# A tower of 16 sequences on one core: the token product of 13 sequences as five products of mixed terms, with the stages reordered

**Trace summary.** The page is one execution under the profiler, slowest core; times in us unless marked ns, Lnnn a source line. Parts: engine busy times, 40 slices in busy tenths (PEclk is TensorE's granted clock), DMA queues, the critical chain, the costliest instruction groups (busy, mean ns, idle before and its releaser), DMA issues.

```text
span 634.0 us, 10961 instructions
## 1 busy us (share of the span) xinstructions
PE 616.9 (97%) x4288; PEld 611.0 (96%) x4288; DVE 477.3 (75%) x1072; ACT 435.0 (69%) x639; POOL 145.5 (23%) x147
## 2 busy tenths in 40 slices
PE   9999899999999999999999999999999999999885
PEld 9898799999999999999999999999999999999785
DVE  5875876787858778785877868587786868778774
ACT  5687765949678494866849586694958769495843
POOL 5313213031131302213030221304013130400230
PEclk9998899999999999999999999999999999999989
DMA  8300001001010000101001010100101010000001
GB/s 326 121 2 1 1 0 31 20 1 50 2 49 1 26 23 2 49 1 46 4 9 41 1 50 1 42 8 4 47 1 48 2 39 11 2 25 1 24 1 48
DMA packets 9608, 18.39 MB, mean 29 GB/s; under 512 B 582, under 2 KB 6486, under 8 KB 9174
## 3 DMA queue, kind: packets, MB, share of 16 engines
q1 hardware_dynamic: 9270, 17.43, 8.5%
q10 hardware_dynamic: 288, 0.28, 0.3%
HBM read 11.67 MB, written 6.05 MB: 28 GB/s over the span
## 4 chain that ended last, share of the span: by engine, by line
PE 82%; issue 7%; DVE 5%; ACT 3%; POOL 1%; DMA 1%; DVEq 0%; POOLq 0%; ACTq 0%
PE ps L976 79%; PE ps L1034 3%; DVE uc L729 1%; POOL rstd L315 1%; DMA par<-params 1%; DVE sp L639 0%; DVE state L767 0%; DVE sums L708 0%; POOL sums L350 0%; ACT sums L417 0%; ACT decay L493 0%; ACT w_sign L411 0%; DVE state L774 0%; POOL sums L328 0%; ACT u_h L466 0%
## 5 line engine op out<-in xcount | busy, mean ns | idle before, releaser
L976 PE MATMUL ps<-u_h,wg_h 128*128 128x370 f32 x288 | 96.0, 333 | 1.0 <-DVE u_l L749 1.0
L976 PE MATMUL ps<-u_h,wg_l 128*128 128x370 f32 x288 | 95.4, 331 | 0.0
L976 PE MATMUL ps<-u_l,wg_h 128*128 128x370 f32 x288 | 95.1, 330 | 0.0
L976 PE MATMUL ps<-xb_h,w_sign 128*128 128x370 f32 x256 | 87.6, 342 | 2.5 <-DVE xb_l L760 2.4
L976 PE MATMUL ps<-w_sign,g_l 128*123 128x256 f32 x384 | 88.9, 281 | 0.0
L976 PE MATMUL ps<-w_sign,g_h 128*123 128x256 f32 x384 | 88.9, 281 | 0.0
L315 POOL TENSOR_TENSOR rstd<-var_eps,mhalf 123x3 f32<-123x3 f32 (+2 forms) x46 | 35.9, 780 | 226.0 <-DVE var_eps L700 226.0
L976 PE MATMUL ps<-xb_l,w_sign 128*128 128x370 f32 x256 | 86.0, 336 | 0.0
L729 DVE SCALAR_TENSOR_TENSOR uc<-ps,par,uc 128x368 f32<-128x368 f32 (+2 forms) x144 | 76.9, 591 | 2.0 <-ACT uc L451 1.6
L976 PE MATMUL ps<-tok_wh,x_h 128*123 128x256 f32 x270 | 76.5, 288 | 0.0
L513 ACT ACTIVATE g<-ps,par,alpha 128x369 f32<-128x369 f32 x128 | 74.3, 668 | 2.3 <-PE ps L976 2.1
(11 more groups left out here) (131 smaller groups left out, 1571.0 us busy)
## 6 DMA issues: line engine op xcount, KB each, us to landing
x_raw<-xT SPq DMA_DIRECT2D x16, 375.0 KB, 9.2
out<-sums SPq DMA_DIRECT2D x15, 369.0 KB
g<-wgT SPq DMA_DIRECT2D x1, 1152.0 KB, 10.6
sums<-w1T SPq DMA_DIRECT2D x1, 1024.0 KB, 5.7
g<-w2T SPq DMA_DIRECT2D x1, 1024.0 KB, 5.0
sums<-wtokT SPq DMA_DIRECT2D x2, 384.0 KB, 6.0
uc<-wiT SPq DMA_DIRECT2D x1, 768.0 KB, 8.3
sums<-woT SPq DMA_DIRECT2D x1, 384.0 KB, 7.2
```

Of the source, the lines that this page charges most:

```text
L976: ins = pe.matmul(acc, a, b, start=(first and k == 0), stop=(last and k == len(pairs) - 1))
```

**Starting point.**

- median of 3 runs: 634.33 us (634.22 to 636.63)
- time of the profiled execution: 636.16 us
- its span in the profile: 634.0 us
- TensorE matmuls, busy: 616.9 us (97%)
- VectorE, busy: 477.3 us (75%)
- ScalarE, busy: 435.0 us (69%)
- GpSimd, busy: 145.5 us (23%)
- granted TensorE clock: 0.99 of full speed
- chain that ended last: TensorE 82%

**Task.**

```python
h = concat(x[0:369], x[3:372], x[6:375], axis=features) @ W.T + b       # the token product
# gated recurrence on the normed h
gate, u = split(layernorm(h) @ Wi.T)                    # 384 each
u = depthwise_conv(u, 4 taps) + conv_b
forget, inp = split(u @ Wg.T + bg)
alpha = exp(-8 * softplus(forget_base) * sigmoid(forget))
xt = sqrt(1 - alpha**2 + 1e-6) * sigmoid(inp) * u
state[t] = alpha[t] * state[t-1] + xt[t]
h = h + (gelu(gate) * state) @ Wo.T
# feed-forward with binarized weights (mean magnitude times sign)
h = h + gelu(layernorm(h) @ bw1.T + b1) @ bw2.T + b2
```

**Modification.** The rows are dealt to the three tiles otherwise: row `t` goes to tile `(t // 3) % 3`, and the host orders the input and the output for that. The three shifts of the token product are then whole steps between blocks: with `x0` to `x4` the input delayed by 0 to 4 blocks, output tile `s` is `x[s] W0 + x[s+1] W1 + x[s+2] W2`. From sequence 3 on, these three outputs come from five products of mixed inputs `v[0]` to `v[4]` with mixed weights `gw[0]` to `gw[4]` (`W0/2`, `(W0+2W1+4W2)/6`, `W2`, `-(W0-W1+W2)/6` and `-(W0+W1+W2)/2`), in two chunks of 128 features each, which makes 5 x 2 x 3 = 30 matmuls of 123 rows by 256 columns; the direct form makes 3 x 6 x 3 = 54. Sequences 0, 1 and 2 keep the direct form. GpSimd makes five differences of the raw input, VectorE combines them with three instructions, ScalarE rounds all five terms to their high part and GpSimd subtracts for the low part. VectorE puts the five products together to the three outputs with eight instructions (three before). The mixed weights are made once, in body 1. Where buffers are now shared, some waits are new. The input is loaded one body earlier, and `y` and `xa` are written by tile, in runs of three elements. In the bodies from 2 on, TensorE's order is forget gates, token product, transposes, input gates, feed-forward; ScalarE makes `decays` before the tanh of the input gates; VectorE makes the token outputs and the norm before `input_term`.

```diff
 LAST_PART = ((0, 2), (2, 4), (4, 6), (6, 8))
 TAPS = 4
 NJ = len(SHIFTS) * KX
+NQ, NR = 41, 3
+X_AT = (0, NR * (NQ + 1), 2 * NR * (NQ + 1))
+DIRECT = 3
+Y_TERMS = (4, 3, 1, 0, 2)
 LN_EPS = 1e-5
...
 BANK_TOK_SECOND = (2, 3, 4)
-BANK_E = (5, 6, 4, 2, 3, 1, 5, 6)
+BANK_E_FIRST = (5, 6, 4, 2, 3, 1, 5, 6)
+BANK_E = (2, 3, 1, 5, 6, 4, 2, 3)
 BANK_T1 = (7, 0)
...
-        x_h, x_l = sb("x_h", [P, KX, T_IN], F32R), sb("x_l", [P, KX, T_IN], F32R)
+        v = sb("v", [P, 5, KX, TT])
+        v_h, v_l = sb("v_h", [P, 5, KX, TT], F32R), sb("v_l", [P, 5, KX, TT], F32R)
...
+        def delayed(a, k, d):
+            at0 = X_AT[d % NR] + NR * (d // NR)
+            return a[:, k, at0:at0 + TT]
...
+            load(2, 0)
             def body(i, p):
-                if exists(i + 2):
-                    load(i + 2, p)
+                if exists(i + 3):
+                    load(i + 3, 1 - p)
...
+            def x_differences(n, p):
+                pool.wait_ge(in_x[p], 8 * (n - p) + 16)
+                pool.wait_ge(x_split, n)
+                x = x_raw[:, p]
+                pool.tensor_tensor(v[:, 1], delays(x, 3), delays(x, 1), ALU.subtract).then_inc(x_diff, 1)
+                pool.tensor_tensor(v[:, 2], delays(x, 4), delays(x, 2), ALU.subtract).then_inc(x_diff, 1)
+                pool.tensor_tensor(v[:, 0], delays(x, 2), delays(x, 0), ALU.subtract).then_inc(x_diff, 1)
+                pool.tensor_tensor(v[:, 3], delays(x, 2), delays(x, 1), ALU.subtract).then_inc(x_diff, 1)
+                pool.tensor_tensor(v[:, 4], delays(x, 3), delays(x, 2), ALU.subtract).then_inc(x_diff, 1)
+            def terms_low(n):
+                pool.wait_ge(x_hi, n + 1)
+                pool.tensor_tensor(v_l[:, :, :, :].rearrange("p j k t -> p (j k t)"),
+                                   v[:, :, :, :].rearrange("p j k t -> p (j k t)"),
+                                   raw(v_h[:, :, :, :]).rearrange("p j k t -> p (j k t)"),
+                                   ALU.subtract).then_inc(x_split, 1)
+            def tok_sums():
+                pool.wait_ge(alpha_sum, 2)
+                pool.tensor_tensor(tok_r, raw(flat_gh[:, 0:NJ * DIM]), raw(flat_gl[:, 0:NJ * DIM]),
+                                   ALU.add).then_inc(tok_whole, 1)
...
             def body(i, p):
...
-                if exists(i + 2):
-                    split_x(i + 2, p)
+                if at(i, 0):
+                    split_x(2, p)
+                if at(i, 1):
+                    x_differences(3, 1)
+                if not at(i, 0) and exists(i + 2):
+                    terms_low(i + 2)
+                if not at(i, 0) and exists(i + 3):
+                    x_differences(i + 3, 1 - p)
                 if not at(i, 0):
                     residual(i, p)
...
+            def terms_high(n):
+                act.wait_ge(x_terms, 3 * (n - DIRECT) + 3)
+                act.wait_ge(tok_done, tok_before(n))
+                act.activation(v_h[:, :, :, :].rearrange("p j k t -> p (j k t)"),
+                               v[:, :, :, :].rearrange("p j k t -> p (j k t)"), ACT.Copy).then_inc(x_hi, 1)
+            def outer_weights(tap_scale, j):
+                tap, scale = tap_scale
+                cols = slice(tap * KX * DIM, (tap + 1) * KX * DIM)
+                for dst, whole in ((gw_h, flat_gh), (gw_l, flat_gl)):
+                    act.activation(dst[:, j].rearrange("p k d -> p (k d)"), raw(whole[:, cols]), ACT.Copy,
+                                   scale=scale).then_inc(gw_hi, 1)
+            def inner_weights():
+                for k, (j, src, scale) in enumerate(((4, tok_sum, -0.5), (3, tok_r1, -1.0 / 6), (1, tok_mix, 1.0 / 6))):
+                    act.wait_ge(tok_mixed, (3, 5, 5)[k])
+                    act.activation(gw_h[:, j].rearrange("p k d -> p (k d)"), src, ACT.Copy,
+                                   scale=scale).then_inc(gw_hi, 1)
             x_part(0, 0)
...
-                    act.activation(xa_h[:, c, 0:T], ps[:, banks[c], 0:T], ACT.Copy).then_inc(xa_hi, 1)
+                    act.activation(by_time(xa_h[:, c, 0:T]), by_tile(ps[:, banks[c], 0:T]), ACT.Copy).then_inc(xa_hi, 1)
...
+                        act.wait_ge(w_lo, 3)
+                    if at(n, 2):
+                        act.wait_ge(gw_lo, 3)
                     act.activation(beta[:, :, :], decay[:, n % 2], ACT.Square).then_inc(sq_ready, 1)
+                    if n > 1:
+                        xb_parts(n - 1)
...
-                gates_tanh(i, range(KH, 2 * KH) if at(i, 1) else range(2 * KH))
                 if at(i, 1):
+                    gates_tanh(i, range(KH, 2 * KH))
                     decays(i)
+                    outer_weights((0, 0.5), 0)
                     xb_parts(i - 1)
+                    outer_weights((2, 1.0), 2)
                     act.wait_ge(w_lo, 3)
                     act.wait_ge(alpha_ready, 1)
                 else:
-                    xb_parts(i - 1)
+                    gates_tanh(i, range(KH))
                     decays(i)
+                    act.preload_act_table_set("gelu_and_others")
...
                 if exists(i + 2):
-                    x_part(i + 2, p)
+                    terms_high(i + 2)
                 u_parts(i + 1)
+                if at(i, 1):
+                    inner_weights()
...
+            def tok_outputs(n, stage):
+                hn, pst = h[0:TT, n % NH], [ps[0:TT, b] for b in tok_banks(n)]
+                done, had = tok_before(n), 3 * DIRECT + 8 * (n - DIRECT)
+                m1, m2, m4 = pst[0][:, 0:DIM], pst[0][:, DIM:2 * DIM], pst[2][:, 0:DIM]
+                m3, m0 = pst[1][:, 0:DIM], pst[1][:, DIM:2 * DIM]
+                def out(k, t, ins):
+                    ins.then_inc(h_ready, 1)
+                    dve.wait_ge(h_ready, had + k)
+                    if t is not None:
+                        dve.bn_stats(stats[0][0:TT, t], hn[:, t]).then_inc(bn_ready[0], 1)
+                if stage == 0:
+                    dve.wait_ge(tok_done, done + 2)
+                    need(dve, outb_ready, n - NH + 1)
+                    out(1, None, dve.tensor_tensor(hn[:, 0], m1, row[0:TT, 0], ALU.add))
+                    dve.tensor_tensor(hn[:, 1], hn[:, 0], m2, ALU.subtract).then_inc(h_ready, 1)
+                    dve.tensor_tensor(hn[:, 2], hn[:, 0], m2, ALU.add).then_inc(h_ready, 1)
+                    dve.wait_ge(tok_done, done + 4)
+                    dve.wait_ge(h_ready, had + 3)
+                    out(4, 1, dve.scalar_tensor_tensor(out=hn[:, 1], in0=m3, scalar=2.0, in1=hn[:, 1],
+                                                       op0=ALU.mult, op1=ALU.add))
+                    out(5, None, dve.tensor_tensor(hn[:, 0], m0, hn[:, 2], ALU.add))
+                    out(6, 0, dve.tensor_tensor(hn[:, 0], m3, hn[:, 0], ALU.add))
+                else:
+                    dve.wait_ge(tok_done, done + 5)
+                    out(7, None, dve.tensor_tensor(hn[:, 2], m4, hn[:, 2], ALU.add))
+                    out(8, 2, dve.scalar_tensor_tensor(out=hn[:, 2], in0=m3, scalar=4.0, in1=hn[:, 2],
+                                                       op0=ALU.mult, op1=ALU.add))
+            def x_combine(n, p):
+                k = n - DIRECT
+                dve.wait_ge(x_diff, 5 * k + 5)
+                dve.scalar_tensor_tensor(out=v[:, 0:3:2], in0=v[:, 0:2], scalar=-2.0, in1=v[:, 1:3],
+                                         op0=ALU.mult, op1=ALU.add).then_inc(x_terms, 1)
+                dve.scalar_tensor_tensor(out=v[:, 3], in0=v[:, 3], scalar=-2.0, in1=v[:, 4],
+                                         op0=ALU.mult, op1=ALU.add).then_inc(x_terms, 1)
+                dve.wait_ge(x_terms, 3 * k + 2)
+                dve.scalar_tensor_tensor(out=v[:, 4], in0=delays(x_raw[:, p], 1), scalar=-2.0, in1=v[:, 4],
+                                         op0=ALU.mult, op1=ALU.add).then_inc(x_terms, 1)
+            def mix_weights():
+                dve.wait_ge(tok_whole, 1)
+                dve.wait_ge(xt_ready, 2)
+                dve.tensor_tensor(tok_sum, tok_r0, tok_r2, ALU.add).then_inc(tok_mixed, 1)
+                dve.scalar_tensor_tensor(out=tok_mix, in0=tok_r1, scalar=2.0, in1=tok_r0,
+                                         op0=ALU.mult, op1=ALU.add).then_inc(tok_mixed, 1)
+                dve.wait_ge(tok_mixed, 1)
+                dve.tensor_tensor(tok_sum, tok_sum, tok_r1, ALU.add).then_inc(tok_mixed, 1)
+                dve.wait_ge(tok_mixed, 2)
+                dve.scalar_tensor_tensor(out=tok_mix, in0=tok_r2, scalar=4.0, in1=tok_mix,
+                                         op0=ALU.mult, op1=ALU.add).then_inc(tok_mixed, 1)
+                dve.wait_ge(tok_mixed, 3)
+                dve.scalar_tensor_tensor(out=tok_r1, in0=tok_r1, scalar=-2.0, in1=tok_sum,
+                                         op0=ALU.mult, op1=ALU.add).then_inc(tok_mixed, 1)
+            def mixed_low():
```

(166 more changed lines are left out.)

36 lines of the change are left out of this document (19 added, 17 removed).

**After the run.** Run time went up by 1.0%.

The changed kernel takes 641.52 us (median of 4 runs, 640.74 to 642.84) where the kernel before takes 634.96 us (4 runs, 634.22 to 636.63). The ratio is 1.010, with a 95% interval of 1.007 to 1.013: slower by 1%, where 621 us were forecast.

The account below looks back on a forecast made before the run. TensorE bounds the steady part before; VectorE was expected to take over at 35.6 us a period. 21 us saved over 13 periods, less 3 for GpSimd and 5 for mixed weights, leaves 13 us: 621 us, range 610 to 632.

Parts of the forecast that it names:

- TensorE: 24 matmuls of 0.117 us less per sequence: Token product on TensorE: 30 of 54 matmuls left, 2.8 us less per sequence, period 34.4 us if TensorE stayed the limit.
- VectorE takes over: Steady loop: VectorE's work sums to a 35.6 us period, saving 1.6 us instead of 2.8, 21 us over 13 periods.
- three stretches of 5.8, 11.1 and 18.7 us: VectorE's loop: u_l's end to scaling's end 5.8, changed middle 11.1, first beta multiplication to next u_l's end 18.7 us.
- "I put 3 us in all": GpSimd's added subtractions, about 6.6 us ahead of the power VectorE's second norm waits for: 3 us lost in all.
- The third stretch of VectorE's loop: VectorE, first multiplication by beta to the end of the next u_l: claimed to stay at 18.7 us.
- The mixed weights cost VectorE about 5 us, once.: Making the mixed weights, once, on VectorE: about 5 us taken back from the gain.
- The strongest way to the other side.: Slower three-element runs, GpSimd's chain holding the norm over 1 us a period: period 37.3, about 640 us; slower given 0.07.

**Why the prediction was wrong.**

The change was forecast to make the kernel faster by 2% (621 us), and it made it slower by 1% (641.52 us).

**The main cause.** GpSimd's new subtractions and VectorE's instructions shut each other out. In 12 bodies the five differences of 246 elements that GpSimd makes for a later sequence fall on VectorE's three subtractions for `u_l` (the low part of the input of the gates), which then take 2.95 us instead of 1.44; the first five, in body 1, fall on the norm, the multiplication by beta and the scan. VectorE sets the period of the changed kernel (the time from one `u_l` to the next), so nearly all of it is lost time. With the five differences cut from 123 columns to one, and all waits kept, the kernel took 622.71 us: they cost 18.8 us. With the same work merely begun after `u_l` it took 632.06 us, 0.4% less than the kernel before (ratio 0.996, 0.994 to 0.998). The Trainium skill, in "SBUF — State Buffer", section "SBUF: two separate sides", states that VectorE and GpSimd share a pair of ports as an exclusive lock, taken for a whole instruction by whichever starts first, and that VectorE needs it in a two-port mode, or when both its inputs are in SBUF and GpSimd's instruction reads SBUF. The runs here agree. With GpSimd's five subtractions added to the kernel before, which took 639.11 us instead of 634.36, either VectorE's three took 1.44 us and GpSimd's five 4.07, or VectorE's took 2.49 and GpSimd's 3.42. And the taps of the convolution, which have one input in PSUM, took 3.13 us under GpSimd's low part (`v_l`, 2.92 us) as in a late body in which GpSimd was idle.

**TensorE: 24 matmuls of 0.117 us less per sequence, a period of 34.4 us if it stayed the limit.** The matmuls went. But the period went only from 37.24 to 37.0 us; nearly all of the 2.8 us became waits of TensorE, since it no longer was the limit.

**VectorE takes over, with a period of 35.6 us.** Right, and not by luck: with the differences out of the way the period was 35.49 us. The forecast added up VectorE's loop from three stretches of 5.8, 11.1 and 18.7 us; there they measured 5.8, 10.8 and 18.9. A further 1 us a period taken out of VectorE's combining gave back 0.4 us (617.65 us), and then VectorE waited 0.5 us a body for ScalarE's tanh. So the change would have been worth 1.7 us a period, not 2.8, even with GpSimd free of cost.

**"I put 3 us in all" to GpSimd's growth.** This is the step that failed. It looked at GpSimd's work as a chain only, and asked whether the power for the second norm would come late. It came no later: VectorE waited 0.97 us for it before and after. What the step lacked was the cost of the same microseconds to the neighbour: 18.8 us instead of 3. The third stretch of VectorE's loop, from the first multiplication by beta to the end of the next `u_l`, was to stay at 18.7 us and took 20.4. The data for a guess stood in the timelines of the kernel before: GpSimd's split of the input began 3.5 us before `u_l` and took 1.9 us, so the 4.6 us of new work behind it had to lie over `u_l`, whose two inputs are both in SBUF. The effect itself could be seen there too, once. In body 1 VectorE had two small instructions beside GpSimd's residual sums (67.95 to 70.10 us) that took 0.52 and 0.60 us, and 0.17 each in a later body. VectorE's timeline, kernel before:

```profile
68.90 0.52 DVE L690 TENSOR_TENSOR moment<-stats 123x6 f32<-123x6 f32 x1
...
69.52 0.60 DVE L693 TENSOR_SCALAR moment<-moment 123x3 f32<-123x3 f32 x1
```

**The mixed weights cost VectorE about 5 us, once.** Too small, in the same way. Cut to one column, the once-only work on the mixed weights gave back 7.3 us (634.22 us). VectorE's eight instructions are only one part of it; GpSimd's single sum of 1536 elements held the norm in body 1 (4.15 us instead of 1.06).

**The strongest way to the other side.** It gave about 640 us, through slower accesses in runs of three elements and a late power. The time was near by luck, the mechanism was not the one that ran: the late power did not come, and the runs of three cost VectorE's loop about 0.3 us a period (below).

With both terms corrected (18.8 us for 3, 7.3 us for 5) the sum closes: 634.96 - 21 (13 periods at the forecast 1.6 us) + 18.8 + 7.3 = 640.1 us, against 641.52 measured. With the differences and the once-only work both cut to one column the kernel took 616.06 us, where the forecast without the two terms is 614.0.

**What to carry to other kernels.**

Work that is moved to GpSimd is not free because GpSimd is idle: lay it on the timeline and see which VectorE instructions it will cover. Those with both inputs in SBUF, and such a one as the norm here, wait for it; those that read one input from PSUM do not. If it must run, let it wait for the sensitive stretch to end: one wait gave back 9.5 of the 18.8 us here. Then look at what it covers in its new place: here two instructions of 0.17 and 0.16 us took 0.48 and 0.59, and that set the period again. And when the busiest engine is relieved, add up the next engines' loops first, one by one: here VectorE's stood 1.7 us below the old period, and 0.4 us below that VectorE waited for ScalarE.

**What the runs showed of the hardware.**

- One GpSimd instruction can hold a VectorE instruction for its whole length: a norm of three tiles took 4.15 us beside a GpSimd sum of 3.42 us, and 1.06 us alone.
- Where short instructions meet, the order of the starts decided in the bodies that were read. When a GpSimd subtraction was under way first, the two engines took turns: three VectorE subtractions of 0.53 us took 1.01 to 1.05 us each, and GpSimd's of 0.7 us took 0.9 to 1.0 us. When VectorE's first began 0.04 us ahead of GpSimd's, VectorE's three ran through in 1.44 us and GpSimd's waited for all three: one of 0.59 us took 1.86, and one of only two elements, 0.20 us elsewhere, took 1.45.
- The statistics of the norm, one input in SBUF, took 1.08 us for three tiles wholly beside GpSimd's differences, and 1.07 without them; the norm itself, also with one tensor input, was held, and so were the small instructions on the moments.
- ScalarE copied 1107 elements, read from SBUF in runs of three, in 1.42 us, and in order in 1.13 us. VectorE's subtraction behind it went from 1.31 to 1.40 us. On VectorE, from the start of the gating in front of the copy to `g_l` behind it, 4.46 us became 4.74 (with the differences cut). Two copies of 369 elements read from PSUM took 0.85 to 0.88 us together both in order and in runs of three, so not every access in runs of three is slow. The timelines of ScalarE for the first, before and after:

```profile
308.98 1.13 ACT L533 ACTIVATE y_h<-state 128x1107 fp32r<-128x1107 f32 x1 [0.94 <-DVE state L780]
```

```profile
318.62 1.42 ACT L661 ACTIVATE u_h<-state 128x1107 fp32r<-128x1107 f32 x1 [3.08 <-DVE state L981]
```
